# Moving one small product in TensorE's queue: the adapter's up product behind the second middle product

### What is the reference?

```python
# layer 0: expert MLP, residual, norm
h = gelu(x @ Wi[e] + bi[e]);  x = norm(h @ Wo[e] + bo[e] + x) * g + b
# layer 1: one Euler step of a stencil on the 256 x 256 grid
x = maximum(x + dt * stencil(x), 0)
# layer 2: one of three MLPs (or zeros), residual, norm
out = gelu(x @ w1) @ w2        # or gelu(gelu(x @ w1) @ w2) @ w3
x = norm(x + out) * gamma + beta
# layer 3: adapter of width 64, residual, norm
hid = gelu(x @ down + down_b) @ expert_W[d] + expert_b[d] + domain_emb[d]
x = norm(hid @ up + up_b + x) * ln_gamma + ln_beta
```

### What does the change do?

In the full steps, layer2_out(l2, c) is now called before up_product(l3).

```diff
                     rows_of_stencil(ln0)
+                if l2.on:
+                    layer2_out(l2, c)
                 if l3.on and not ended:
                     up_product(l3)
-                if l2.on:
-                    layer2_out(l2, c)
```

### What does the profiler show before the change?

The page is one execution under the profiler, slowest core; times in us unless marked ns, Lnnn a source line. Parts: engine busy times, 40 slices in busy tenths (PEclk is TensorE's granted clock), DMA queues, the critical chain, the costliest instruction groups (busy, mean ns, idle before and its releaser), DMA issues.

```text
span 397.9 us, 9024 instructions
## 1 busy us (share of the span) xinstructions
PE 369.7 (93%) x2342; PEld 324.6 (82%) x2343; DVE 325.5 (82%) x739; ACT 247.3 (62%) x601; POOL 144.4 (36%) x239
## 2 busy tenths in 40 slices
PE   8879895999999999999999999999999999988871
PEld 6778775989888898989898989898998989866750
DVE  1369999999769998999995999999986968886464
ACT  1635291657739494949495585858582955646552
POOL 0101161323325362626261444444441613544451
PEclk9998996999999999999999999999999999999997
DMA  6997790939329594959594595959590953324424
GB/s 214 339 352 254 259 340 14 309 71 317 63 81 285 156 284 109 296 127 297 131 297 93 197 232 191 238 186 243 184 245 7 303 119 61 78 37 82 87 49 111
DMA packets 33854, 73.00 MB, mean 183 GB/s; under 512 B 9506, under 2 KB 12066, under 8 KB 29730
## 3 DMA queue, kind: packets, MB, share of 16 engines
q1 hardware_dynamic: 24178, 55.39, 40.1%
q0 software_dynamic: 8928, 16.26, 24.2%
q10 hardware_dynamic: 720, 1.00, 0.8%
HBM read 64.48 MB, written 4.19 MB: 173 GB/s over the span
## 4 chain that ended last, share of the span: by engine, by line
PE 70%; DVE 7%; ACT 4%; DMA 3%; issue 3%; POOL 2%; ACTq 0%; SPq 0%; DVEq 0%; POOLq 0%
PE o_ps L1071 21%; PE h_ps L1043 17%; PE l2o_ps L1043 7%; PE l2h_ps L1043 6%; PE l_ps L1181 3%; PE l_ps L1182 3%; PE l2h_ps L1121 3%; PE pair_ps L1085 3%; PE pair_ps L1158 2%; PE pair_ps L1173 2%; DMA wi_sb<-in_wi 2%; ACT r L563 1%; DMA p_plus<-edges 1%; POOL rstd L408 1%; PE h_ps L1080 1%
## 5 line engine op out<-in xcount | busy, mean ns | idle before, releaser
L1071 PE MATMUL o_ps<-wo_sb,hT 128*128 128x256 f32 x512 | 116.6, 382 | 0.7 <-ACT hT L594 0.7
L1071 PEld LDWEIGHTS o_ps<-wo_sb,hT 128*128 128x128 f32 x512 | 95.0, 190 | 13.9 <-issue 1.2
L594 ACT ACTIVATE hT<-h_ps,wo_sb 128x256 f32<-128x256 f32 x128 | 51.9, 472 | 67.9 <-PE h_ps L1043 60.9
L1043 PE MATMUL h_ps<-xT_hi,wi_lo 128*128 128x256 f32 x256 | 73.7, 288 | 5.9 <-ACT hT L594 3.3
L1043 PE MATMUL h_ps<-xT_hi,wi_hi 128*128 128x256 f32 x256 | 73.1, 286 | 0.0
L1043 PE MATMUL h_ps<-xT_lo,wi_hi 128*128 128x256 f32 x256 | 73.1, 285 | 0.0
L1043 PEld LDWEIGHTS h_ps<-xT_hi,wi_lo 128*128 128x128 f32 x256 | 49.7, 194 | 6.9 <-issue 6.2
L1043 PEld LDWEIGHTS h_ps<-xT_lo,wi_hi 128*128 128x128 f32 x256 | 49.7, 194 | 0.1
L1043 PEld LDWEIGHTS h_ps<-xT_hi,wi_hi 128*128 128x128 f32 x256 | 49.7, 194 | 0.0
L877 DVE TENSOR_TENSOR wi_lo<-wi_sb,wi_hi 128x512 fp32r<-128x512 f32 x64 | 41.1, 685 | 0.4 <-ACT wi_hi L556 0.4
L563 ACT ACTIVATE r<-r,norm_shift,rstd 128x256 f32<-128x256 f32 x64 | 35.1, 604 | 9.8 <-POOL norm_shift L410 9.8
(11 more groups left out here) (137 smaller groups left out, 893.1 us busy)
## 6 DMA issues: line engine op xcount, KB each, us to landing
wo_sb<-in_wo SPq DMA_DIRECT2D x15, 1028.0 KB, 9.3
wi_sb<-in_wi SPq DMA_DIRECT2D x15, 1024.0 KB, 5.4
xT_sb<-in_xT SPq DMA_DIRECT2D x16, 256.0 KB, 2.8
x_sb<-in_x SPq DMA_DIRECT2D x16, 256.0 KB, 9.7
rows_sb<-in_rows SPq DMA_DIRECT2D x16, 256.0 KB, 11.2
x_sb<-in_bias POOLq DMA_DIRECT2D x16, 256.0 KB, 9.9
x<-in_bias POOLq DMA_DIRECT2D x16, 256.0 KB, 7.0
x<-beta_sb POOLq DMA_DIRECT2D x15, 256.0 KB, 3.3
```

What stands on the lines that cost most here:

```text
L594: nc.scalar.activation(hT[at.buf][:, it, :], h_ps[:, it % 4, :], ACT.Gelu, bias=wo_sb[at.buf][:, BI + it:BI + it + 1]).then_inc(h_act, 1)
L1043: mm = nc.tensor.matmul(target, lhs, rhs, start=(n == 0), stop=(n == len(passes) - 1))
L1071: mm = nc.tensor.matmul(o_ps[:, s, :], hT[at.buf][:, it, s * P:(s + 1) * P], wo_sb[at.buf][:, it * H:(it + 1) * H], start=(it == 0), stop= ...
```

### What were the times without the change?

| | |
|---|---|
| time, median of 3 runs | 401.32 us (399.16 to 403.26) |
| the profiled execution: its time, its span | 399.56 us, 397.9 us |
| busy: TensorE matmuls, weight loads | 93%, 82% of the span |
| busy: VectorE, ScalarE, GpSimd | 82%, 62%, 36% |
| chain that ended last: TensorE, VectorE, ScalarE | 70%, 7%, 4% |
| mean granted TensorE clock | 0.981 of full speed |

### What happened to the run time?

Slower: a run takes 2.6% more time than it did.

The kernel after takes 410.76 us (median of 6 runs, 408.80 to 412.93) against 400.62 us before (6 runs, 399.16 to 403.26). The ratio is 1.026, with a 95% interval of 1.0232 to 1.0289: slower by 10.4 us by the ratio, between 9.3 and 11.6; the two medians lie 10.1 us apart.

The account below looks back on a forecast made before the run. TensorE's in-order queue was taken to bound the kernel. A price of 0.7 us less a gain of about 0.05, times 13 steps, adds 8.5 us to 401.3: 409.8 us, range 405.0 to 414.0.

Parts of the forecast that it names:

- TensorE sets the pace, and nothing absorbs a delay: In the full steps TensorE carries 70% of the chain of waits; nothing in its queue absorbs the 8.5 us.
- The up product in front stood in a gap that is there anyway: The second middle product waits for hB_lo anyway, so moving the up product away gains 0.0 to 0.1 us per step.
- The price behind, 0.7 us: Behind the second middle product, the up product pushes the next hidden product: estimated 0.7 us per step, at least 0.30.
- the way in: The small wait on TensorE before the up product: 0.33 us in front, expected to shrink between shorter passes behind.
- the way out: The small wait on TensorE before what follows the up product: 0.37 us in front, expected to shrink behind.
- Thirteen equal steps: The up product moves in 13 full steps, each taken to lose the same 0.65 us.
- The sum: Over the full steps: 0.7 us less a gain of about 0.05, that is 0.65 x 13 = 8.5 us.
- The rival, no loss: Second middle product held by the up product: 0.1 us per step back, up product vanishes; about 400 us (within 1%: 0.14).

### Why was the prediction right, and which term was off?

The kernel became slower by 10.4 us by the ratio of the runs (9.3 to 11.6), from 400.62 to 410.76 us; forecast were 409.8 us, with a range of 405 to 414. Thirteen full steps go through the changed lines: twelve in which the next sequence's hidden product follows on TensorE, and a last one in which none does.

**TensorE sets the pace, and nothing absorbs a delay.** Right in eleven of the twelve steps, and this is the main cause of the measured outcome: behind the second middle product the up product takes about 0.83 us of TensorE's time, and the next hidden product starts that much later. Those eleven steps are 0.79 to 0.86 us longer in the trace, at a granted clock of 1.00. With the up product left in front, and only an extra pair of the same shape over zeros put behind the second middle product, the kernel took 409.82 us against 399.94. In that kernel the twelve steps were 9.8 us longer, though nothing waited for the pair and the up product's result was as early as before. In the third step, something did absorb the delay: before, TensorE waited there for a DMA transfer of the stencil's edges (idle 0.85 us in front of the stencil's loads), after for 0.19 us only; the second middle product also started 0.21 us sooner behind the stencil there, and the step took 20.93 us against 20.96.

**The up product in front stood in a gap that is there anyway.** Right for the most part. The second middle product waits for hB_lo, the low part of its operand, which VectorE makes; in a step of mid-run it starts 1.00 to 1.02 us after the stencil's last load, with the up product in front or without it. Putting a pair over zeros into the empty place again left the time at 410.94 us. The forecast gain of 0.0 to 0.1 us per step was 0.00 in nine of the thirteen steps. In the other four the up product had held the second middle product a little: it started 0.96 us after the stencil before, and 0.92, 0.92, 0.75 and 0.93 us after it with the new order.

**The price behind, 0.7 us.** Too small; this is the term of the sum that was mis-sized. It measured 0.83 us: 0.20 us more on the way in, 0.30 us of loads, 0.33 us on the way out. The forecast took both ways to shrink among shorter passes. Only the way in shrank; the way out measured 0.33 us. The 0.37 us that had been read for the way out held about 0.04 us of waiting for hB_lo. With two pairs over zeros behind, the kernel took 414.05 us, and the second pair cost 0.43 us more per step: so about 0.40 us of the 0.83 belong to the change to 64-row passes and back, and the rest to the pair itself.

**Thirteen equal steps.** Wrong for the third, as said, and for the last. In the last no hidden product follows that could be pushed. The cost came by another way, which the prediction did not have: the late up product held VectorE's residual for 1.15 us, and with it the next transposes on TensorE, which write to the PSUM tile that the residual reads. With the new order in this step alone the stretch from there on was 1.2 us longer in the trace, and the time 0.9 us (0.3 to 1.6). In seven of the other twelve steps VectorE has other work in hand when the up product is done; in five its residual waits, for 0.23 us four times and 0.55 us once. TensorE does not feel it there, as the hidden product's 5.8 us lie before those transposes.

**The sum.** Forecast were 13 x 0.65 = 8.5 us. By the traces it is 9.0 us in the twelve steps and 0.9 to 1.2 us in the last, about 10 us, as the medians have it (10.1 us). Eleven steps at 0.82 in place of 0.65 us add 1.9 us, the third step takes 0.7 off, and the last adds 0.3 to 0.5. So two of the misses partly cancel. That the forecast time came within 1.0 us of the measured one is in part luck: it started from 401.3 us, the median of the first three runs of the kernel before, which is 0.7 us above that of all six.

**The rival, no loss.** By it the second middle product was held by the up product, and the up product would vanish between the shorter passes. The first half holds in four steps, for 0.03 to 0.21 us; the second nowhere.

### What carries over to other kernels?

In an engine's queue that is worked off in order and has no slack, a small operation cost nothing that these runs could measure in front of a wait that the queue had to sit out anyway, and its full price, 0.83 us with the way in and out, in front of work that was ready. So look for the queue's holes first, and read them by what releases the instruction behind the hole, not by the name that the profile gives them. Then look at who waits for the moved result at the ends of the pipeline, where nothing lies between to hide the delay: here the last step, where a result for which VectorE waited 1.15 us made the run 0.9 us longer.

### What did the runs show of the hardware?

- A pair of 64-row matmuls, 256 columns each in fp32, takes 0.43 us on TensorE when another such pair stands before it, and 0.83 us between passes over 128 rows in fp32r.
- The profile put the waits at the sides of such a pair down to issue: 0.33 us in front of the up product in the kernel before, 0.33 us behind it in the kernel after. The same word stood at the second middle product's wait for hB_lo, 1.01 us, with nothing in front of it. Only the finish time of hB_lo, 0.14 us before the start, told them apart.
- Going from fp32r to fp32 passes, both over 128 rows and 128 columns, cost no idle time (0.12 us from load to load); going from 128 to 64 columns in fp32 left TensorE idle for 0.33 us.
- The hole of 1 us in each step left the granted clock at 1.00 in the twelve steps.
